# A three-layer GRU graph network with an attention layer: attention re-associated, the gate chain kept in PSUM, work moved between engines

**Profiler page.** The page is one execution under the profiler, slowest core; times in us unless marked ns, Lnnn a source line. Parts: engine busy times, 40 slices in busy tenths (PEclk is TensorE's granted clock), DMA queues, the critical chain, the costliest instruction groups (busy, mean ns, idle before and its releaser), DMA issues.

```text
span 461.1 us, 8208 instructions
## 1 busy us (share of the span) xinstructions
PE 449.4 (97%) x2612; PEld 382.7 (83%) x2612; DVE 423.1 (92%) x1101; ACT 352.6 (76%) x637; POOL 159.3 (35%) x165
## 2 busy tenths in 40 slices
PE   8999999999999999999999999999999999998985
PEld 7778778898888889888898988889898888887675
DVE  4988889999999999999999999999999999989986
ACT  3565767878879787887978788797978879695882
POOL 3233271262533326253332625333252623041110
PEclk9999999999999999999999999999999999999999
DMA  7320020301203030110303021020202100000001
GB/s 313 115 92 1 4 111 2 114 11 50 80 24 114 25 114 15 49 77 24 114 25 114 23 57 60 24 114 25 114 24 54 62 25 0 25 1 24 2 23 48
DMA packets 7675, 26.43 MB, mean 57 GB/s; under 512 B 848, under 2 KB 1360, under 8 KB 5584
## 3 DMA queue, kind: packets, MB, share of 16 engines
q1 hardware_dynamic: 7632, 25.90, 15.5%
HBM read 21.70 MB, written 4.19 MB: 56 GB/s over the span
## 4 chain that ended last, share of the span: by engine, by line
PE 91%; DVE 5%; ACT 1%; issue 1%; POOL 1%; DMA 1%; DVEq 0%
PE X L1261 19%; PE G L1392 10%; PE G L1377 5%; PE Z L1245 5%; PE R L1245 5%; PE R L1246 5%; PE R L1247 5%; PE Z L1247 5%; PE Z L1246 5%; PE X L1311 3%; PE G L1347 3%; PE HN L1247 2%; PE HN L1245 2%; PE HN L1246 2%; PE IN L1245 2%; PE IN L1247 2%
## 5 line engine op out<-in xcount | busy, mean ns | idle before, releaser
L1261 PE MATMUL X<-A_ring,nat_hi 128*128 128x512 f32 x192 | 76.5, 399 | 0.0
L1261 PE MATMUL X<-A_ring,nat_lo 128*128 128x512 f32 x192 | 75.2, 392 | 0.0
L278 POOL TENSOR_TENSOR hT_lo<-hT,hT_hi 128x512 fp32r<-128x512 f32 x19 | 25.1, 1321 | 116.2 <-ACT hT_hi L388 100.4
L1392 PEld LDWEIGHTS G<-hp,probT 128*128 128x128 f32 x480 | 59.0, 192 | 2.1
L1392 PE MATMUL G<-hp,probT 128*128 128x128 f32 x480 | 60.8, 275 | 0.0
L430 ACT ACTIVATE tz<-Z,bias 128x512 f32<-128x512 f32 x48 | 33.1, 691 | 28.4 <-PE Z L1247 27.1
L291 POOL TENSOR_SCALAR ve<-mv 128x4 f32<-128x4 f32 x16 | 8.8, 551 | 125.0 <-DVE mv L870 125.0
L463 ACT ACTIVATE e<-g,nb 128x512 f32<-128x512 f32 x64 | 46.1, 721 | 4.2 <-DVE nb L904 3.4
L464 ACT ACTIVATE e<-g,nb 128x512 f32<-128x512 f32 x64 | 45.5, 710 | 0.0
L911 DVE SCALAR_TENSOR_TENSOR prob<-e 128x512 f32<-128x512 f32 x64 | 42.9, 672 | 0.9 <-ACT e L464 0.7
L1261 PEld LDWEIGHTS X<-A_ring,nat_hi 128*128 128x128 f32 x192 | 36.1, 188 | 8.4 <-DVE nat_lo L796 0.8
(11 more groups left out here) (149 smaller groups left out, 1247.9 us busy)
## 6 DMA issues: line engine op xcount, KB each, us to landing
adj_raw<-in_adj SPq DMA_DIRECT2D x16, 1024.0 KB, 4.9
x_ring<-in_x SPq DMA_DIRECT2D x16, 256.0 KB, 2.7
out_x<-out_sb SPq DMA_DIRECT2D x8, 256.0 KB, 2.0
out_x<-inner_in SPq DMA_DIRECT2D x7, 256.0 KB, 2.0
inner_in<-in_inner SPq DMA_DIRECT2D x1, 384.0 KB, 6.0
outer_in<-in_outer SPq DMA_DIRECT2D x1, 325.0 KB, 5.5
out_x<-inner_in SPq DMA_DIRECT2D x4, 64.0 KB, 1.9
```

Of the source, the lines that this page charges most:

```text
L1261: mm = pe.matmul(X[:], part[s][:, c], A_ring[:, (k - s) % RING, c], start=(c == 0 and part is nat_hi), stop=(c == C - 1 and part is nat_lo))
L1392: mm = pe.matmul(own[:, c * D:(c + 1) * D], probT[:, c, j], hp[:, (k + 3) % RING, j, 0:D], start=(j == 0), stop=(j == C - 1))
```

**Old kernel.**

| what | before |
|---|---|
| time, median of 3 runs | 462.84 us (462.79 to 462.85) |
| the profiled execution: span | 461.1 us, 8208 instructions |
| PE busy | 449.4 us, 97% |
| PE weight loads busy | 382.7 us, 83% |
| DVE busy | 423.1 us, 92% |
| ACT busy | 352.6 us, 76% |
| POOL busy | 159.3 us, 35% |
| chain that ended last | PE 91%, DVE 5%, ACT 1%, issue 1%, POOL 1%, DMA 1% |
| mean granted TensorE clock | 0.998 of full speed |

**Computes.**

```python
# layer norm and ReLU, then three times:
m = jnp.einsum('bnd,de->bne', h, weight[i])
aggr = jnp.einsum('bst,bsd->btd', A, m)             # A = (adj != 0)
h = _gru_cell(aggr, h, w_ih, w_hh, b_ih, b_hh)      # r, z: sigmoid; n: tanh; (1 - z) * n + z * h
# x = x + h; layer norm and ReLU again (call it h2), then attention:
h = jnp.einsum('bsf,of->bso', x, W)                 # x is h2 here
f_i = h @ a1
f_j = h @ a2
e = f_i[:, :, None] + f_j[:, None, :]
e = jnp.where(e >= 0, e, ALPHA * e)                 # ALPHA = 0.2
att = jnp.where(adj > 0, e, NEG)
att = jax.nn.softmax(att, axis=2)
h_prime = jnp.einsum('bij,bjo->bio', att, h)        # x = x + h_prime
```

**Modification.** Four things change, and the calls of all engines are put in a new order.

Attention is computed as (P h2) W^T and no longer as P (h2 W^T). The numerators are split into fp32r parts as they leave PSUM (`turned_prob` on ACT for the high part, `turned_prob_low` on DVE for the rest), h2 is split as well (`normed2_high` on ACT, `normed2_low` on POOL), `weighted_sum` makes twelve fp32r matmuls of 512 columns in place of the sixteen fp32 products of `attend`, and `project` applies W^T to the result. h2 is no longer transposed. The scores of both sides come from h2 times two row vectors (`weighted` on POOL, `terms` on DVE). The leaky ReLU is done on ACT by Prelu (`leaky`), the mask and the row minimum on DVE (`scores`), and one exponential per chunk with its row sum on ACT (`exps`) replaces two exponentials and a maximum. The last two graphs keep the old product form.

The gate chain overwrites the PSUM banks HN and IN, where it had SBUF tiles of its own. PE may therefore start on HN only after `rv` was made, and on IN only after the state was written.

The second norm is applied by four ACT instructions and no longer by two POOL instructions.

In the middle iterations two of the three rests of the state (`state_low` of layers 0 and 2) go from DVE to POOL. In the start, one DVE instruction makes the first graph's offset in place of two on POOL.

```diff
+    def by_product(i):
+
+
+        return last_step(i) or gru_done(i)
...
-            def centre2(i, k):
-
-                if on(i, GA) and not last_step(i) and not gru_done(i):
-                    pool.wait_ge(mv2_done, (i - (GA - 1)) * C)
-                    pool.tensor_tensor(x2c[:], x2[:, i % 3], mv2[:, :, 0:1].broadcast_to([P, C, D]),
-                                       ALU.subtract).then_inc(x2c_done, 1)
...
-            def normed2(i, k):
-
-                if on(i, GA) and not last_step(i) and not gru_done(i):
-                    pool.wait_ge(x2c_done, i - (GA - 1))
-                    pool.wait_ge(rstd2_done, i - (GA - 1))
-                    pool.tensor_tensor(h2n[:], x2c[:], rstd2[:].rearrange("p (c o) -> p c o", o=1).broadcast_to([P, C, D]),
-                                       ALU.mult).then_inc(h2n_done, 1)
+            def weighted(i, k):
+
+                if on(i, GA) and not by_product(i):
+                    pool.wait_ge(h2n_done, i - (GA - 1))
+                    if i == GA:
+                        pool.wait_ge(wa_rows_done, 1)
+                    if i > GA:
+                        pool.wait_ge(f_done, i - GA)
+                    pool.tensor_tensor(y[:], h2n[:].rearrange("p c (o d) -> p c o d", o=1).broadcast_to([P, C, 2, D]),
+                                       wa[:].rearrange("p (o t) d -> p o t d", o=1).broadcast_to([P, C, 2, D]),
+                                       ALU.mult).then_inc(y_done, 1)
+
+            def normed2_low(i, k):
+
+                if on(i, GA) and not by_product(i):
+                    pool.wait_ge(h2_hi_done, i - (GA - 1))
+                    pool.tensor_tensor(h2_lo[:, i % 2], h2n[:], h2_hi[:, i % 2].bitcast(F32),
+                                       ALU.subtract).then_inc(h2_lo_done, 1)
 
             def full(i):
-                natural_low0(i - 1, (i - 1) % RING)
+                state_low(i - 2, (i - 2) % RING, 1)
+                state_low(i - 1, (i - 1) % RING, 0)
                 scale2(i - 1, (i - 1) % RING)
-                centre2(i - 1, (i - 1) % RING)
-                normed2(i - 1, (i - 1) % RING)
+                weighted(i - 1, (i - 1) % RING)
                 norm_scale(i, i % RING)
-                state_low(i - 1, (i - 1) % RING, 1)
+                state_low(i - 1, (i - 1) % RING, 2)
+                normed2_low(i - 1, (i - 1) % RING)
+                natural_low0(i, i % RING)
...
-                    act.activation(hnb[:], HN[:], ACT.Identity, bias=bias[:, 2:3]).then_inc(hnb_done, 1)
+                    act.activation(HN[:], HN[:], ACT.Identity, bias=bias[:, 2:3]).then_inc(hnb_done, 1)
...
-                    act.activation(gn[:], npre[:], ACT.Tanh, bias=vecs[:, 2:3]).then_inc(gn_done, 1)
+                    act.activation(IN[:], IN[:], ACT.Tanh, bias=vecs[:, 2:3]).then_inc(gn_done, 1)
+
+            def normed2(i, k):
+
+                if on(i, GA) and not by_product(i):
+                    act.wait_ge(off2_done, i - (GA - 1))
+                    if i > GA:
+                        act.wait_ge(h2_lo_done, i - GA)
+                        act.wait_ge(y_done, i - GA)
+                    for c in range(C):
+                        last = act.activation(h2n[:, c], x2[:, i % 3, c], ACT.Relu, bias=off2[:, c:c + 1], scale=rstd2[:, c:c + 1])
+                    last.then_inc(h2n_done, 1)
+
+            def normed2_high(i, k):
+
+                if on(i, GA) and not by_product(i):
+                    act.wait_ge(h2n_done, i - (GA - 1))
+                    act.copy(h2_hi[:, i % 2], h2n[:]).then_inc(h2_hi_done, 1)
...
+            def leaky(i, k, c):
 
                 if on(i, GB):
                     if c == 0:
-                        act.wait_ge(nb_done, (i - (GB - 1)) * 2)
-                    if c == 2 and gru_done(i - 1):
-                        act.wait_ge(nb_done, (i - (GB - 2)) * 2)
-                    if c >= 2:
-                        act.wait_ge(prob_done, (i - GB) * C + (c - 1))
-                    act.activation(e1[:, c % 2], g[:, k % 2, c], ACT.Exp, bias=nb1[:, k % 2, c:c + 1])
-                    act.activation(e2[:, c % 2], g[:, k % 2, c], ACT.Exp, bias=nb2[:, k % 2, c:c + 1], scale=SLOPE).then_inc(exp_done, 1)
+                        act.wait_ge(fj_mm, i - (GB - 1))
+                        if by_product(i - 1):
+                            act.wait_ge(hp_done, 1 + gru_done(i - 1))
+                    fi = hp[:, (i - 1) % 2, c, D:D + 1] if by_product(i - 1) else f[:, (i - 1) % 2, c, 0:1]
+                    act.activation(e(i)[:, c], (HN if gru_done(i - 1) else G0)[:], ACT.Prelu, bias=fi,
+                                   alpha=SLOPE).then_inc(e_done, 1)
+
+            def exps(i, k, c):
+
+                if on(i, GB):
+                    act.wait_ge(g_done, (i - GB) * C + (c + 1))
+                    act.activation(e(i)[:, c], e(i)[:, c], ACT.Exp, bias=nmax[:, k % 2, c:c + 1], scale=-1.0,
+                                   accum_out=psums[:, k % 2, c:c + 1]).then_inc(exp_done, 1)
 
             def turned_prob(i, k, c):
 
                 if on(i, GB) and not gru_done(i - 1):
                     act.wait_ge(prob_turned, (i - GB) * C + (c + 1))
-                    act.copy(probT[:, c], G1[:]).then_inc(probT_done, 1)
+                    if last_step(i - 1):
+                        act.copy(probT(i)[:, c], G1[:]).then_inc(probT_done, 1)
+                    else:
+                        act.copy(probT_hi[:, :, c * P:(c + 1) * P],
+                                 (G1, G2)[c % 2][:].rearrange("p (j q) -> p j q", j=C)).then_inc(probT_hi_done, 1)
+
+            def weighted_sum(i, k):
+
+                if on(i, GB) and not by_product(i - 1):
+                    act.wait_ge(uT_mm, i - (GB - 1))
+                    act.copy(uT[:], G2[:]).then_inc(uT_done, 1)
...
-                    dve.scalar_tensor_tensor(out=rv[:], in0=tr[:], scalar=1.0, in1=hnb[:], op0=ALU.add,
+                    dve.scalar_tensor_tensor(out=rv[:], in0=tr[:], scalar=1.0, in1=HN[:], op0=ALU.add,
...
-                    dve.tensor_tensor(npre[:], rv[:], IN[:], ALU.add).then_inc(npre_done, 1)
+                    dve.tensor_tensor(IN[:], rv[:], IN[:], ALU.add).then_inc(npre_done, 1)
...
-                    dve.scalar_tensor_tensor(out=fresh[:], in0=tz[:], scalar=-1.0, in1=gn[:], op0=ALU.add,
+                    dve.scalar_tensor_tensor(out=IN[:], in0=tz[:], scalar=-1.0, in1=IN[:], op0=ALU.add,
...
-                    dve.scalar_tensor_tensor(out=hT[s + 1][:], in0=kept[:], scalar=0.5, in1=fresh[:], op0=ALU.mult,
+                    dve.scalar_tensor_tensor(out=hT[s + 1][:], in0=kept[:], scalar=0.5, in1=IN[:], op0=ALU.mult,
...
+            def offset2(i, k):
+
+                if on(i, GA) and not by_product(i):
+                    dve.wait_ge(rstd2_done, i - (GA - 1))
+                    dve.scalar_tensor_tensor(out=off2[:], in0=mv2[:, :, 0], scalar=-1.0, in1=rstd2[:], op0=ALU.mult,
+                                             op1=ALU.mult).then_inc(off2_done, 1)
...
+            def terms(i, k):
+
+                if on(i, GA) and not by_product(i):
+                    dve.wait_ge(y_done, i - (GA - 1))
+                    dve.tensor_reduce(f[:, i % 2], y[:], AX.X, ALU.add).then_inc(f_done, 1)
+
             def scores(i, k, lo=0, hi=C):
 
                 if on(i, GB):
-                    dve.wait_ge(fj_mm, i - (GB - 1))
                     for c in range(lo, hi):
-                        dve.tensor_tensor_reduce(out=g[:, k % 2, c], in0=(HN if gru_done(i - 1) else G0)[:], in1=neg_ring[:, k, c], scale=1.0,
-                                                 scalar=-3.0e38, op0=ALU.add, op1=ALU.max,
-                                                 accum_out=gmax[:, k % 2, c:c + 1]).then_inc(g_done, 1)
-
-            def offsets(i, k, lo=0, hi=C):
-
-                if on(i, GB):
-                    n = i - (GB - 1) + (lo > 0)
-                    fi = hp[:, (k + 3) % RING, lo:hi, D]
-                    dve.wait_ge(g_done, (i - GB) * C + hi)
-                    dve.wait_ge(hp_done, i - (GB - 1))
-                    dve.tensor_tensor(top[:, lo:hi], fi, gmax[:, k % 2, lo:hi], ALU.add).then_inc(top_done, 1)
-                    dve.wait_ge(top_done, n)
-                    dve.scalar_tensor_tensor(out=ltop[:, lo:hi], in0=top[:, lo:hi], scalar=SLOPE, in1=top[:, lo:hi], op0=ALU.mult,
-                                             op1=ALU.max).then_inc(ltop_done, 1)
-                    dve.wait_ge(ltop_done, n)
-                    dve.tensor_tensor(nb1[:, k % 2, lo:hi], fi, ltop[:, lo:hi], ALU.subtract).then_inc(nb_done, 1)
-                    dve.scalar_tensor_tensor(out=nb2[:, k % 2, lo:hi], in0=fi, scalar=SLOPE, in1=ltop[:, lo:hi], op0=ALU.mult,
-                                             op1=ALU.subtract).then_inc(nb_done, 1)
-
-            def probabilities(i, k, c):
-
-                if on(i, GB):
-                    dve.wait_ge(exp_done, (i - GB) * C + (c + 1))
```

(258 more changed lines are left out.)

849 lines of the change are left out of this document (495 added, 354 removed).

**Forecast.** The prediction took TensorE (PE) to bound the steady state. From 462.8 us it subtracted 13 us of PE's relief left after waits and 2.5 us for start and end, giving about 447 us, range 440 to 458 us.

**Outcome.** Change in run time: -3.3%.

The changed kernel took 448.57 us in the median of 4 runs (447.73 to 449.31), the kernel before, run beside it, 462.83 us (462.79 to 462.85). The ratio is 0.9674, with a 95% interval of 0.9653 to 0.9695: 14.3 us were gained.

What follows compares the result with a forecast made beforehand.

Steps and rivals of the forecast that it cites:

- PE's relief: Attention per graph on PE: 4.00 us removed, 2.76 us added, so 1.24 us less in each of 14 graphs, 17 us in all.
- That VectorE could follow: Steady state: VectorE's work shrinks about 0.7 us per graph, leaving it at some 98% of the shortened iteration.
- The new reduction: VectorE, each graph: the added reduction of 1024 elements takes an estimated 1.1 us, from twice the time of 512.
- ScalarE was put at 2 us more work per graph: ScalarE gains four norm pieces and two copies, loses three evictions: an estimated 2 us more per graph, about 90%.
- a quarter of PE's gain is lost to waits: Steady state, above all banks HN and IN, held longer: a quarter of PE's gain goes to waits, 13 us remain.
- The feared wait for a VectorE pass at each layer: PE waits 0.69 us at each graph's three layers, 29 us over 14 graphs, ending at 476 us; slower: chance 0.09.
- the moved rests: VectorE, each graph: it loses two state rests of 685 ns, counted within its about 0.7 us smaller work.
- The start: Start of the kernel: the shorter first offset gains about 1 us.
- The end: End of the kernel: 1 to 2 us gained because VectorE has fewer passes there.

**Why the prediction was right, and where its steps missed.**

The prediction was 447 us; the kernel took 448.57 us and had taken 462.83. The total is near because PE's relief, its main term, was sized well. Of the smaller terms several missed, and that they nearly cancel is luck.

**The main cause** is the shorter instruction stream of PE. Attention as (P h2) W^T in fp32r parts needs twelve matmuls of 512 columns, 2.80 us per graph, where sixteen fp32 products and the transposes of h2 took 4.00 us. PE was busy for all of the steady state before (241.41 of 241.41 us), and is after (231.04 of 231.12 us). The iteration went from 26.79 to 25.63 us. With five such matmuls (1.17 us per graph) added to the changed kernel and nothing else undone, the iteration took 26.83 us again and the kernel 465.06 us, beside 464.26 us of the kernel before.

**PE's relief per graph** was put at 1.24 us and measured 1.16 to 1.20 us, since the new matmuls come every 0.233 us and not every 0.230 us. That step held. Over 14 graphs it is 16.2 us.

**That VectorE could follow** held, closely: it was put at some 98% of the shortened iteration and measured 97.7%. The new reduction was put at 1.1 us "from twice the time of 512", though twice the 685 ns of a pass is 1.37 us; it took 1.21 us. ScalarE was put at 2 us more work per graph and about 90%; it has 1.2 us more (22.0 and 23.2 us) and stands at 91%.

**That a quarter of PE's gain is lost to waits, in the PSUM banks HN and IN above all, since the gate chain holds them longer,** was wrong. PE waited for 0.08 us in the 231.12 us of the middle, and in the whole run its matmuls into IN waited 0.2 us for the state, and those into HN show no wait for the gate chain. The feared wait for a VectorE pass at each layer did not come either.

**What the gate chain in PSUM is worth** the prediction had backwards: it saw a risk in it, and it is a condition of the gain. A VectorE pass with both sources in SBUF that starts while a wide GpSimd pass reads SBUF stands still until that one ends, and the change gives GpSimd 2.6 us more work per graph. With the chain back in SBUF, and all else changed, the kernel took 489.45 us, 5.6% more than the kernel before; the stretched passes (1044 ns in place of 685 for one of them) add up to about that. With GpSimd's passes then narrowed to an eighth from graph 7 on, the pass fell to 687 ns and the kernel to 462.32 us. The prediction subtracted the moved rests from VectorE as if GpSimd's work were free; moved alone in the kernel before, they stretched one group of VectorE's passes from 672 to 804 ns.

**The moved rests** (the low parts of the state, made by GpSimd now) are a condition as well. Back on VectorE in eight iterations, they gave it 26.2 us of work in each, more than PE has, and the kernel took 457.36 us. Moved alone in the kernel before, they gave 462.91 us beside 464.26, for PE was the limit there.

**The start** was to gain about 1 us by the shorter first offset and did not. h0, the normed input, was begun 1.3 us earlier (6.51 against 7.84 us), but the first transposes then waited for the end of PE's warm-up matmuls, which are 8.44 us long here and were 7.56 us before; they began at 9.79 us against 9.54. The gain was there in another run of the same start: with the extra matmuls added later in the kernel, the warm-up took 7.01 us and the transposes began at 8.36 us.

**The end** was to gain 1 to 2 us because VectorE has fewer passes there. Behind graph 15's transposes of h0 the kernel after is 3.5 us shorter, but three of the 14 graphs with the new attention fall there, and 3 x 1.16 us is 3.5 us: PE's relief again, which the prediction had counted into its first term. One call that transposes numerators, 0.45 us, has moved out of this stretch besides. So nothing is left for VectorE's fewer passes; what they gave by themselves was not tested.

Added up, the prediction took 17 us of relief, lost 4 us of it to waits and gained 2.5 us at the start and the end. Measured are 16.2 us of relief and 14.1 us in the span: about 2 us were lost at the start, in the interval that opens the steady state and at the end together. The waits were counted some 4 us too high, and the start and the end about as much too well.

**What to carry to other kernels.**

When an engine is busy for all of a steady state, price its instructions from start to start and the sum of what is removed is the gain, provided that every other engine's work fits in the new period; take that work as a mean over many iterations, since one iteration misled here by 0.7 us.

Before work moves from VectorE to GpSimd, look at which VectorE passes read two SBUF tiles: each of them that starts within a wide GpSimd pass can stand still until it ends (here for up to 1.4 us). A chain of elementwise passes that begins in a PSUM bank can be kept there, written in place, so that every pass has one source outside SBUF; the longer hold of the bank cost PE a wait of 0.2 us in the whole run here.

**What the runs showed of the hardware.**

The contention is not visible in VectorE's waits. A pass that stands still counts as busy, so the stretched kernel shows VectorE busy for 199.1 of 204 us in the middle and ends with VectorE in the chain, as if it had too much work. The sign is a group whose mean lies above that of like groups (1044 against 685 ns).

The warm-up of PE is not of one length. Matmul records in stretches of 2 us, first the changed kernel, then the one with the extra matmuls:

```profile
3.00:5.00 2.00, 2.00 (x11) 1.00 0.98 400
5.00:7.00 2.00, 2.00 (x11) 1.00 0.97 385
7.00:9.00 2.00, 2.00 (x18) 1.00 1.09 441
```

```profile
3.00:5.00 2.00, 2.00 (x13) 1.00 0.93 385
5.00:7.00 2.00, 2.00 (x20) 1.00 0.95 378
7.00:9.00 2.00, 2.00 (x21) 1.00 1.09 443
```

The same 48 records come at about 11 and later at about 20 per 2 us, and the step comes some 2 us earlier in the second run, while the column of the granted clock reads 1.00 throughout. The start of the changed kernel rests on this length. The changed kernel's four runs spread over 1.6 us and the four of the kernel before, run beside them, over 0.06 us; that the warm-up is the reason was not shown.

The row sum that ScalarE gathers with an exponential is not free. It leaves an instruction of its own, 210 ns in the mean, and the exponentials then start 0.71 us apart (411.39 to 412.10) where those of the kernel before started 0.61 us apart (424.88 to 425.49).
